# Start of a Mamba-2 and mixture-of-experts kernel: order of the first loads, of ScalarE's first copy and of the step length

### What is the reference?

```python
x = x + mamba(layernorm(x));  x = x + moe(layernorm(x))

def mamba(x):                      # INNER 1024, 64 heads of 16, state 128, chunks of 128 tokens
    zxbcdt = x @ W_in + b_in       # 512 x 2368: z 1024, xBC 1280, dt 64
    z, xBC, dt = split(zxbcdt)
    xBC = silu(causal_conv(xBC, conv_w) + conv_b)      # 4 taps, each feature by itself
    x, B, C = split(xBC)           # 1024, 128, 128
    dt = clip(softplus(dt + dt_bias), 0.001, 0.1)
    a = -exp(A_log) * dt
    y = ssd(x * dt, a, B, C) + D * x                   # chunk by chunk, decays exp(cumsum differences)
    y = rmsnorm(y * silu(z)) * norm_w
    return y @ W_out + b_out
```

### Which lines change?

ScalarE issues the loads of the three per-head rows (A_log and the two bias rows) ahead of those of the convolution and norm parameters. Its exponential of A_log moves from ahead of the loop to step -1, behind the copy of the first transposed rows. The weights for x group 0 and for B and C are loaded earlier in SyncE's queue. VectorE adds the bias rows after it has made the convolution's columns, and in step -1 it does the step length of chunk 0 ahead of the convolution of x group 0. TensorE turns the parameter rows after it has turned the first chunk's rows, at the end of step -2, and waits for the columns' copy only in its first cumulative sum.

```diff
--- before.py
+++ after.py
@@ -354,12 +354,12 @@
 
             load_x(0)
             load_w(DT0, PROJ, wdt_in)
+            load_wx(0)
             load_wx(2)
-            load_wx(0)
+            load_w(B0, DT0, wbc_in)
             load_wz(1)
             load_x(1)
             load_wx(1)
-            load_w(B0, DT0, wbc_in)
             load_wz(0)
             sp.dma_start(wout[:, :, :], W_out.rearrange("(k p) h -> p k h", p=P)).then_inc(wout_in, 16)
 
@@ -572,20 +572,23 @@
             def spread(dst, src, done):
                 vec(dst, src.rearrange("(a n) -> a n", a=1).to_broadcast([P, src.shape[0]]), done)
 
+            spread(neg_a[:, :], A_log, heads_in)
+            spread(bdt[:, :], b_in[DT0:PROJ], heads_in)
+            spread(poly[:, :], dt_bias, heads_in)
             vec(rows[0:40, :], conv_w.rearrange("j a (t p) -> (j a t) p", p=P), rows_in)
             vec(rows[40:50, :], b_in[X0:DT0].rearrange("(t p) -> t p", p=P), rows_in)
             vec(rows[50:60, :], conv_b.rearrange("(t p) -> t p", p=P), rows_in)
             vec(rows[60:68, :], norm_w.rearrange("(t p) -> t p", p=P), rows_in)
             vec(rows[Z_ROW:Z_ROW + KI, :], b_in[Z0:X0].rearrange("(t p) -> t p", p=P), rows_in)
             vec(dhead[:, :], D_param.rearrange("(t j) -> t j", j=TH), rows_in)
-            spread(neg_a[:, :], A_log, heads_in)
-            spread(bdt[:, :], b_in[DT0:PROJ], heads_in)
-            spread(poly[:, :], dt_bias, heads_in)
             spread(bo[:, 0:256], b_out[0:256], bo_in)
             spread(bo[:, 256:512], b_out[256:512], bo_in)
-            act.wait_ge(heads_in, 16 * 3)
-            nc.scalar.activation(neg_a[:, :], neg_a[:, :], ACT.Exp).then_inc(aset, 1)
             act.wait_ge(consts, 4)
+
+            def decay_rates():
+
+                wait(heads_in, 16 * 3)
+                nc.scalar.activation(neg_a[:, :], neg_a[:, :], ACT.Exp).then_inc(aset, 1)
 
             def take_xnT(n):
 
@@ -713,6 +716,8 @@
                 differences(s - 1, 0, 1)
                 tanh_z(s - 1, 0)
                 take_xnT(s + 1)
+                if s == -1:
+                    decay_rates()
                 tanh_x(s, 0)
                 decays(s - 1, 0)
                 differences(s - 1, 1, 0)
@@ -996,8 +1001,6 @@
                 dve.wait_ge(consts, 4)
                 nc.vector.tensor_copy(cols[:, :], bank[0][:, 0:ROWS + KI]).then_inc(vset, 1)
                 dve.wait_ge(vset, 1)
-                dve.wait_ge(heads_in, 16 * 3)
-                nc.vector.tensor_tensor(bdt[:, :], bdt[:, :], poly[:, :], ALU.add)
                 nc.vector.tensor_scalar(hzb[:, :], cols[:, Z_ROW:Z_ROW + KI], 0.5, None, ALU.mult)
                 own.then(nc.vector.tensor_scalar(hw[:, :], cols[:, 0:40], 0.5, None, ALU.mult))
                 nc.vector.tensor_scalar(hb[:, :], cols[:, 50:60], 0.5, None, ALU.mult)
@@ -1012,6 +1015,8 @@
                                                   cols[:, 40:50].unsqueeze(1).to_broadcast([P, HALO + 1, CT]),
                                                   ALU.mult))
                 nc.vector.tensor_tensor(hb[:, :], hb[:, :], lead[:, HALO, :], ALU.add).then_inc(conv_set, 1)
+                dve.wait_ge(heads_in, 16 * 3)
+                own.then(nc.vector.tensor_tensor(bdt[:, :], bdt[:, :], poly[:, :], ALU.add))
                 dve.wait_ge(aset, 1)
                 own.then(nc.vector.tensor_scalar(neg_a[:, :], neg_a[:, :], -1.0, None, ALU.mult))
                 dve.wait_ge(xd_zero, 2)
@@ -1070,11 +1075,14 @@
                 dt_in(s + 1)
                 carried_y(s - 1, 1)
                 carried_y(s - 1, 0)
+                if s == -1:
+                    steplen(0)
                 convolve_x(s + 1, 0)
                 silu_x(s, 0)
                 decay_weights(s)
                 add_diag(s - 1, 1)
-                steplen(s + 1)
+                if s > -1:
+                    steplen(s + 1)
                 if s == CHUNKS:
                     early_stats()
                 masked(s - 1, 1)
@@ -1102,12 +1110,14 @@
         def _(pe):
             wait = Waits(pe)
             pe.wait_ge(consts, 4)
-            pe.wait_ge(rows_in, 16 * 6)
-            nc.tensor.transpose(bank[0][:, 0:ROWS], rows[:, :], ident[0:ROWS, 0:ROWS])
-            pe.wait_ge(drow_rd, 1)
-            nc.tensor.transpose(bank[0][:, D0:D0 + KI], drow[:, :], ident[0:KI, 0:KI]).then_inc(cols_ps, 1)
-            pe.wait_ge(vset, 1)
             xd_flat = xd[:, :, :, :].rearrange("p a h c -> p a (h c)")
+
+            def turn_parameters():
+
+                wait(rows_in, 16 * 6)
+                nc.tensor.transpose(bank[0][:, 0:ROWS], rows[:, :], ident[0:ROWS, 0:ROWS])
+                wait(drow_rd, 1)
+                nc.tensor.transpose(bank[0][:, D0:D0 + KI], drow[:, :], ident[0:KI, 0:KI]).then_inc(cols_ps, 1)
 
             def turn_xn(n):
                 if here(n):
@@ -1180,6 +1190,7 @@
             def cumulate(n):
 
                 if here(n):
+                    wait(vset, 1)
                     wait(adt_rd, n + 1)
                     diagonal_taken(n - 2, 1)
                     nc.tensor.matmul(bank[CUM][0:HEADS, 3 * HEADS:3 * HEADS + P], adt[:, :], tri[:, :],
@@ -1350,6 +1361,8 @@
 
             for s in range(-3, CHUNKS + 4):
                 step(s)
+                if s == -2:
+                    turn_parameters()
             early_turns()
 
     nc.clear_and_free_semaphores(signals)
```

### Where does the old version spend its time?

One profiled execution on the slowest core, in us unless ns is written; L12 is line 12 of the kernel. 1 busy time (PEld: TensorE's weight loads), 2 busy tenths in 40 slices (PEclk: granted clock), 3 DMA queues, 4 the chain that ended last, 5 costly groups with the idle time before them and its releaser, 6 DMA issues. The chain is left out here.

```text
span 1003.2 us, 21617 instructions
## 1 busy us (share of the span) xinstructions
PE 944.6 (94%) x8058; PEld 771.8 (77%) x8058; DVE 726.0 (72%) x1899; ACT 580.0 (58%) x1490; POOL 372.5 (37%) x270
## 2 busy tenths in 40 slices
PE   4988999999999999999999769989999999999995
PEld 4985887788779878877887438777778888888873
DVE  4899999999999999999998657876322222222597
ACT  0697889999999999898999911111012222222000
POOL 2144465336524543563267520766601111111000
PEclk9999999999999999999999979989999999999999
DMA  9645656574675567565847709724279999975796
GB/s 310 248 180 169 195 164 200 202 234 171 203 223 188 194 203 224 167 181 207 250 139 229 234 20 386 299 95 174 64 268 351 360 346 358 351 234 174 279 335 236
DMA packets 91699, 226.75 MB, mean 226 GB/s; under 512 B 12738, under 2 KB 29198, under 8 KB 81098
## 3 DMA queue, kind: packets, MB, share of 16 engines
q1 hardware_dynamic: 83056, 211.66, 62.9%
q0 software_dynamic: 7680, 13.31, 3.5%
q10 hardware_dynamic: 858, 0.40, 0.1%
HBM read 174.81 MB, written 62.65 MB: 237 GB/s over the span
## 5 line engine op out<-in xcount | busy, mean ns | idle before, releaser
L638 ACT ACTIVATE L<-L,cum_s 128x128 f32<-128x128 f32 x1024 | 310.4, 395 | 20.5 <-DMA L<-cum_rows 20.5
L1139 PE MATMUL bank<-xnT,win 128*128 128x131 f32 (+1 forms) x2304 | 279.9, 279 | 0.0
L1139 PEld LDWEIGHTS bank<-xnT,win 128*128 128x128 f32 x2304 | 268.2, 193 | 8.7 <-issue 8.7
L536 POOL TENSOR_TENSOR L<-L,cbm 128x2048 f32<-128x2048 f32 x32 | 145.8, 4558 | 3.9 <-ACT L L648 3.7
L1272 PE MATMUL bank<-wout,y 128*128 128x512 f32 x256 | 120.6, 616 | 7.4 <-DVE y L951 7.4
L648 ACT ACTIVATE L<-L 128x2048 f32<-128x2048 f32 x64 | 122.0, 1906 | 0.0
L799 DVE SCALAR_TENSOR_TENSOR cvx<-bank,hw,cvx 128x128 f32<-128x128 f32 x384 | 112.5, 345 | 4.5
L1958 DVE SCALAR_TENSOR_TENSOR tg<-tg,bank 128x256 f32<-128x256 f32 x32 | 13.5, 422 | 136.4 <-ACT tg L1731 136.4
L513 POOL TENSOR_TENSOR dx<-cvx,cols 128x1024 f32<-128x1024 f32 x16 | 33.8, 2110 | 190.0 <-DVE cvx L890 190.0
L1272 PEld LDWEIGHTS bank<-wout,y 128*128 128x128 f32 x256 | 48.7, 197 | 63.1 <-issue 53.7
L1653 POOL DMA_INDIRECT made_rows<-win,dest x32 | 31.2, 974 | 175.3 <-ACT win L1726 170.2
(11 more groups left out here) (255 smaller groups left out, 1527.4 us busy)
## 6 DMA issues: line engine op xcount, KB each, us to landing
L<-cum_rows SPq DMA_DIRECT2D x64, 1024.0 KB, 6.0
made_rows<-zeros SPq DMA_DIRECT2D x16, 1024.0 KB, 6.6
w1s<-in_L_ffn_w SPq DMA_DIRECT2D x32, 512.0 KB, 4.7
w3s<-in_L_ffn_w SPq DMA_DIRECT2D x32, 512.0 KB, 6.3
w2s<-in_L_ffn_w SPq DMA_DIRECT2D x32, 512.0 KB, 7.0
w1s<-made_rows SPq DMA_DIRECT2D x16, 1024.0 KB, 8.7
slot_rows<-zeros SPq DMA_DIRECT2D x16, 520.0 KB, 7.5
win<-slot_rows SPq DMA_DIRECT2D x32, 260.0 KB, 5.4
```

The source lines that it names most:

```text
L536: nc.gpsimd.tensor_tensor(piece, piece, cbm[:, n % 2:n % 2 + 1, :].to_broadcast([P, PH, P]), ALU.mult).then_inc(m_rd[q], 1)
L638: ins = nc.scalar.activation(row, row, ACT.Relu, scale=-1.0, bias=cum_s[:, n % 2, q * PH + h:q * PH + h + 1])
L1139: ins = nc.tensor.matmul(into[:, t * wide:(t + 1) * wide], win[:, k, c0 + t * P:c0 + (t + 1) * P], xnT[:, n % 2, k, HALO - halo:HALO + P], ...
```

### How fast was the old version?

| what | value |
|---|---|
| median of 3 runs | 1006.55 us (1005.12 to 1007.15) |
| the profiled execution | 1005.0 us, its span 1003.2 us |
| TensorE matmul busy | 944.6 us (94%) |
| TensorE weight load busy | 771.8 us (77%) |
| VectorE busy | 726.0 us (72%) |
| ScalarE busy | 580.0 us (58%) |
| GpSimd busy | 372.5 us (37%) |

### What was expected?

A filling pipeline, TensorE and VectorE idle for parameters, bounds the first 26 us. 3.9 + 2.1 = 6.0 us, less 0.5 us at the decay load, clock's share not passed on: 5.5 us; 1001.0 us, from 998.0 to 1004.2.

### Faster or slower?

The kernel now needs 0.52% less time.

The changed kernel takes 1002.11 us (median of 20 runs, 999.81 to 1008.36) against 1007.91 us (20 runs) for the kernel before on the same chips: a ratio of 0.9948, with a 95% interval of 0.9936 to 0.9961, or 5.2 us less (3.9 to 6.4). (The ratio is estimated from all runs; the two medians by themselves are 5.8 us apart, within its interval.) Single runs of one kernel lie up to some 12 us apart, so most of what follows is read from marks in the traces, and the timings are used as a bound on them.

The account below looks back on a forecast made before the run.

Parts of the forecast that it names:

- the head: Opening, ScalarE's copy moved ahead of its exponential: TensorE's first projection starts about 9.2 us in instead of 13.06, 3.9 us gone.
- The step length's 2.1 us: Step length moved ahead of the convolution, into VectorE's wait for the projection: some 2.1 us more off TensorE's path.
- The clock: Stretch at mean clock 0.72 behind TensorE's idle time before the cumulative sum: perhaps 1.5 us of it gone.
- The wait for the broadcast: DMA load for the first decay differences, on the queue with the weights: 5 to 6 us earlier, 0.5 us lost there.
- The strongest way to no gain: Parameter rows land as late as 12 us and decay load waits for weights: only 1 us left, 1005.5 us; within 0.2%: 0.11.

### Why was the prediction right, and where it was wrong?

The kernel was predicted to gain 5.5 us (1001.0 us) and gained 5.2 us (3.9 to 6.4; ratio 0.9948), inside the range and in the direction forecast. That the total came out so near is in part luck: the gain at the head was less than half of the forecast, and first matmuls that happened to run faster in the profiled execution made up for more than half of what was missing.

**The main cause.** TensorE no longer waits 2.08 us for the step length of the first chunk, and it starts its first projection 1.50 us earlier. With a faster run through the first matmuls (below), TensorE reaches the first cumulative sum 5.06 us earlier, and the store of the cumulative sums to DRAM goes 5.37 us earlier. The first decay differences, which ScalarE takes from the broadcast of these sums, start at 32.67 us instead of 37.15 us, and those 4.5 us are found, within 0.2 us, at the last operation of every chunk and in the span (998.8 against 1003.2 us). The step length is the larger part: moved alone, it made the kernel 3.4 us faster (1.1 to 5.8). With all the rest of the change but the step length in its old place, the kernel took the time of before (ratio 1.0001, 0.9979 to 1.0023); its trace had 1.2 us at chunk 11 and nothing at the end of the first layer. So what the earlier first projection brings by itself is seen in the traces' openings and not in a measured time.

**The head was forecast to give 3.9 us and gave 1.5 us.** This is the step that failed. It put the first projection at about 9.2 us; it came at 11.56 us. Three things were left out or undersized. The parameter rows, behind the three broadcasts of the per-head rows on ScalarE's queue, landed at 11.0 us instead of 6.3 us; they ended the wait. The first rows of x, on SyncE's queue, were also late: VectorE took their statistics at 5.18 us instead of 4.03 us. VectorE waited for them, 1.06 to 1.65 us, in all four profiles with the broadcasts ahead, and in none of the four with the old order. And ScalarE's table load of 1.28 us, before hidden under the wait for the per-head rows, now stands between TensorE's transposes and the copy. By the last two alone the copy ended at 10.92 us, so that parameter rows in time would not have given 9.2 us. With the old order of the rows and all else changed, TensorE started at 9.91 us, and that kernel's measured time was the same as with the whole change (ratio 0.9948, 0.9922 to 0.9974); VectorE then waited 0.85 us for the per-head rows, but the step length was still ready almost 4 us ahead of the cumulative sum. The Trainium skill, "ScalarE: Activation LUTs", section "What ACT_TABLE_LOAD costs", gives about 1283 ns for the load itself and 1380 ns more of drain at a switch of sets; the trace agrees with the first, at 1.28 us, and shows nothing of the second at this first load, as the copy's first instruction starts 0.02 us behind it.

**The step length's 2.1 us were right.** The idle time of 2.08 us before the first cumulative sum is gone, and with the step length back in its place it is back, at 2.18 us.

**The clock.** The forecast gave perhaps 1.5 us for the slow stretch behind the idle time, and did not count it in the sum. The z projection there took 3.79 us instead of 5.16 us, so the size was right, and so was leaving it out: it lies behind the sum and moves TensorE's chain (ScalarE's copy of the second chunk's rows came 6.69 us earlier), not the store. What was not forecast is that the clock rose earlier during the first projections, whose 56 matmuls took 7.53 us against 8.94 us. It is not shown to be the change's: in eight profiles these 56 matmuls took 7.53 to 8.94 us, in the three with the old opening 8.94, 7.60 and 8.03 us and in the five with the new one 7.53, 8.73, 8.06, 8.27 and 8.63 us. So of the 4.5 us in this pair of traces up to 1.4 us may be chance, and of the 3.0 us in the trace of the step length alone up to 1.3 us.

**The wait for the broadcast was right in kind, and the queue misread in part.** The forecast was that the load for the first differences comes 5 to 6 us earlier. Its broadcast was issued only 1.76 us earlier (27.81 against 29.57 us), because the store ahead of it needed 5.45 us instead of 1.84 us; but from the broadcast's issue to the differences it took 4.86 us instead of 7.58 us, so they came 4.48 us earlier. That what is won at the start doesn't all last was shown by the changed kernel with the per-head rows back behind the parameter rows: its store went 6.5 us earlier than before, but the broadcast was issued 7.4 us behind it and the differences came only 3.8 us earlier. The Trainium skill, "DMA: Bandwidth & Descriptors", section "Queues, rings and completion order", has each DMA engine consume a ring's descriptors in order; the store of 32 KB that needed 1.84 us on an idle queue and 5.45 us behind the weights agrees. But the weights alone are not the cost. With the output weights taken out of the way the differences still came 10.1 us behind the store: 1 MB of clearing is issued between the store and the broadcast. With that clearing moved behind the broadcast in the kernel before, the way from the store to the differences took 7.5 us instead of 9.4 us; with clearing and weights moved in the changed kernel, 7.6 us.

**Two bounds, and the smaller gain lasts.** Seven kernels were profiled beside the one before: the whole change and six that take, drop or move single parts. In five of these seven the shift at chunk 11 equals, within 0.1 us, the smaller of the shift of the first differences and the shift of ScalarE's copy of the second chunk's rows, which stands for TensorE and VectorE. With the whole change these were 4.48 and 6.69 us, and 4.50 us lasted. With clearing and weights out of the way they were 5.38 and 4.85 us, and 4.84 us lasted. The rule was found in these profiles and not tested on others.

**The strongest way to no gain** was parameter rows as late as 12 us and a broadcast behind the weights. Both came close (11.0 us; a store that needed 5.45 us), but the second cost 0.9 us on the way from the store to the differences (10.31 against 9.42 us), not the whole gain.

Two of the seven fall out of the rule. In the changed kernel with the old order of the per-head rows, and in the one with the load of the output weights moved behind the first broadcasts, another 1.3 and 0.7 us were lost behind chunk 2. Both losses lie in the eight matmuls of the first output projection, which ran at a granted clock of 0.50 for longer: they took 6.71 and 6.14 us, and 5.35 to 5.40 us in the other five. What stays open is why the clock stayed low for longer in these two profiles; each is a single one, and it may be chance. The order of the weight pieces was not tried alone; neither trace shows TensorE waiting for a weight piece in the opening.

### What carries over to other kernels?

In the filling of a pipeline, follow each gain to the next transfer that is released by it: a small store that releases a broadcast shares its queue with everything issued before it, and the broadcast with everything issued in between. Where two chains start the steady state, expect only the smaller gain to last (so it was here in five of seven kernels), and mark one event of each in both traces before summing. Moving small loads to the front of a queue pushes others back (here from 6.3 to 11.0 us) and can delay a load on another queue (here the first rows of x, by 1.1 us or more), and a wait that is taken away uncovers what it hid, such as a table load. The order of the per-head rows, one part of this change, brought nothing that was measured: without it the ratio was the same 0.9948.

### What did the runs show of the hardware?

In an opening the profile's clock column can say 1.00 while the matmuls run at the lower level: 11 of them in 2 us, as in a row with 0.50, where 20 belong to 1.00. The first 8 matmuls of the step length's projection took 1.97 us there, and 1.00 us for the next chunk. The time until the faster spacing varied between profiles with the same opening: the 56 matmuls of the first projections took from 7.53 to 8.73 us in the five kernels with the new one.

An idle time of 2.1 to 2.2 us ahead of the first sum was followed by a stretch at 0.50 in two profiles (before, and all but the step length) and not in a third (the clearing late), where the z projection took 3.79 us; in the five profiles without that idle time it took 3.79 us each time.

A small copy can be held for as long as GpSimd clears memory. VectorE's copy of the D row (8x128) took 0.21 us where it began before GpSimd's clearing of 128x3072 or after it, and 3.23 and 2.70 us in the two profiles where the two ran together (old row order in the changed kernel; the clearing of the second layer's rows late). In the first of these TensorE's last parameter transpose waited for it until 9.71 us. The overlap is read from the traces; no run was made to test it.
